# Latent attention on one core: the projection in three pieces, the rotation and the output turns placed among the maxima, two banks for the search

### What is the reference?

```python
def _L1_attn_ref(x, ...):            # x: 16 x 256 x 128, 16 heads of 8
    ct_q = x @ Wd_q_w + Wd_q_b       # latent, 64 wide
    qt_c = heads(ct_q @ Wu_q_w + Wu_q_b)
    qt_r = heads(_rope(ct_q @ Wq_r_w + Wq_r_b, cos, sin))
    query = qt_c + qt_r
    ct_kv = x @ Wd_kv_w + Wd_kv_b    # latent, 64 wide
    kt_c = heads(ct_kv @ Wu_k_w + Wu_k_b)
    kt_r = heads(_rope(x @ Wk_r_w + Wk_r_b, cos, sin))
    key = kt_c + kt_r
    value = heads(ct_kv @ Wu_v_w + Wu_v_b)
    attn = softmax(einsum('bhqd,bhkd->bhqk', query, key) / scale)
    out = einsum('bhqk,bhkd->bhqd', attn, value)
    return out.reshape(b, s, d_model) @ Wo_w + Wo_b
```

### Which lines change?

The projection of an element is in three functions: one for the two query products, one for the key product, both in bank 0, and one for the values, in bank 1. Query and key products stand at h = 9 and 11 of TensorE's order, the value product at h = 17. VectorE adds the query biases behind the fourth maximum, adds the key bias and makes the products of the rotation behind the eighth, and sums them behind the fourteenth. The search uses two banks (1 and 2) and runs at h = 8 to 15; the queries are turned at h = 6 instead of 5. The turns of the output of element b-1 stand at h = 10 and 12 instead of 2, its norm on VectorE behind the tenth maximum, and the buffer of the heads' output is doubled. The turns for the maxima rows share bank 0. The latent's steps stand two or three heads earlier.

```diff
-SEARCH_BANKS = (1, 2, 5)
-HALF_BANKS = (6, 0)
+SEARCH_BANKS = (1, 2)
+HALF_BANK = 0
...
-def at_project_pe(pe, p, b):
-
+def at_project_pe(pe, p, b, bank, n, cols, done):
+
+    r = slice(n * LATENT, (n + 1) * LATENT)
+    m = cols.stop - cols.start
+    for t in range(NB2):
+        ins = pe.matmul(bank[:, t * m:(t + 1) * m], p.at_c[r, t * P:(t + 1) * P], p.at_u[r, cols], start=True, stop=True)
+    ins.then_inc(done.sem, 1)
+
+
+def at_q_pe(pe, p, b):
+    pe.wait_ge(p.at_kr.sem, p.at_kr.at(b + 1))
+    at_project_pe(pe, p, b, p.bk[0], 0, slice(0, 2 * D), p.at_prp)
+
+
+def at_k_pe(pe, p, b):
+    pe.wait_ge(p.at_q.sem, p.at_q.at(NS1 * b + 2))
+    at_project_pe(pe, p, b, p.bk[0], 1, slice(0, D), p.at_prp)
+
+
+def at_v_pe(pe, p, b):
     pe.wait_ge(p.at_mx.sem, p.at_mx.at(NH * b))
-    for n in range(2):
-        r = slice(n * LATENT, (n + 1) * LATENT)
-        for t in range(NB2):
-            ins = pe.matmul(p.bk[1 + n][:, 2 * t * D:2 * (t + 1) * D], p.at_c[r, t * P:(t + 1) * P], p.at_u[r, :],
-                            start=True, stop=True)
-        ins.then_inc(p.at_prp.sem, 1)
+    at_project_pe(pe, p, b, p.bk[1], 1, slice(D, 2 * D), p.at_prp)
...
-def at_maxima_rows_pe(pe, p, b, half):
-
+def at_maxima_rows_pe(pe, p, b, half, more):
+
+    if half:
+        pe.wait_ge(p.at_q2.sem, p.at_q2.at(2 * b + 1))
+    elif more:
+        pe.wait_ge(p.at_q.sem, p.at_q.at(NS1 * (b + 1) + 3))
     pe.wait_ge(p.at_nm.sem, p.at_nm.at(4 * b + 2 * half + 2))
-    bank = p.bk[HALF_BANKS[half]]
+    bank = p.bk[HALF_BANK]
...
-    if f >= 3:
-        pe.wait_ge(p.at_mx.sem, p.at_mx.at(NH * b + f - 2))
+    if f >= 2:
+        pe.wait_ge(p.at_mx.sem, p.at_mx.at(NH * b + f - 1))
     for n in range(2):
         h = pair % HQ + HQ * (2 * (pair // HQ) + n)
         r = head_rows(h, NPROD)
-        ins = pe.matmul(p.bk[SEARCH_BANKS[f % 3]][:, n * S:(n + 1) * S], p.at_qT[r, h // HQ, t * P:(t + 1) * P],
+        ins = pe.matmul(p.bk[SEARCH_BANKS[f % 2]][:, n * S:(n + 1) * S], p.at_qT[r, h // HQ, t * P:(t + 1) * P],
...
-def at_out_turn_pe(pe, p, b):
-
-    if not isinstance(b, int) or b >= 1:
-        pe.wait_ge(p.at_x.sem, p.at_x.at(b))
-    pe.wait_ge(p.at_op.sem, p.at_op.at(2 * b + 2))
-    for t in range(NB2):
-        for q in range(NHQ):
-            ins = pe.transpose(p.bk[OUT_BANKS[t]][:, q * P:(q + 1) * P], p.at_o[:, q, t * P:(t + 1) * P], p.ident)
+def at_out_turn_pe(pe, p, b, par, t):
+
+    if t == 0:
+        if not isinstance(b, int) or b >= 1:
+            pe.wait_ge(p.at_x.sem, p.at_x.at(b))
+        pe.wait_ge(p.at_op.sem, p.at_op.at(2 * b + 2))
+    for q in range(NHQ):
+        ins = pe.transpose(p.bk[OUT_BANKS[t]][:, q * P:(q + 1) * P], p.at_o[:, par, q, t * P:(t + 1) * P], p.ident)
...
-            pe.wait_ge(p.at_kr.sem, p.at_kr.at(b + min(ahead, 1) + 1))
-            at_maxima_rows_pe(pe, p, b, 1)
-        if behind:
-            if h == 2:
-                at_out_turn_pe(pe, p, b - 1)
-            elif h == 6:
-                at_out_back_pe(pe, p, b - 1)
-            elif h == 8:
-                at_out_pe(pe, p, b - 1)
+            at_maxima_rows_pe(pe, p, b, 1, ahead >= 1)
         if ahead >= 1:
             if h == 3:
                 at_keys_pe(pe, p, b + 1)
-            elif h == 5:
+            elif h == 6:
                 at_queries_pe(pe, p, b + 1)
-            if 7 <= h < NH - 1:
-                for f in range(2 * (h - 7), 2 * (h - 6)):
+            if 8 <= h < NH:
+                for f in range(2 * (h - 8), 2 * (h - 7)):
                     at_search_pe(pe, p, b + 1, 1 - par, f)
-            if h == 12:
-                at_maxima_rows_pe(pe, p, b + 1, 0)
         if ahead >= 2:
-            if h == 4:
+            if h == 2:
                 pe.wait_ge(p.at_q2.sem, p.at_q2.at(2 * b + 2))
                 at_x_pe(pe, p, b + 2)
+            elif h == 4:
+                at_latent_pe(pe, p, b + 2)
             elif h == 7:
-                at_latent_pe(pe, p, b + 2)
+                at_kr_pe(pe, p, b + 2)
             elif h == 9:
-                at_kr_pe(pe, p, b + 2)
+                at_q_pe(pe, p, b + 2)
+            elif h == 11:
+                at_k_pe(pe, p, b + 2)
             elif h == NH + LAG - 1:
-                at_project_pe(pe, p, b + 2)
+                at_v_pe(pe, p, b + 2)
+        if h == 13 and ahead >= 1:
+            at_maxima_rows_pe(pe, p, b + 1, 0, ahead >= 2)
+        if behind:
+            if h == 10:
+                at_out_turn_pe(pe, p, b - 1, 1 - par, 0)
+            elif h == 12:
+                at_out_turn_pe(pe, p, b - 1, 1 - par, 1)
+            elif h == 14:
+                at_out_back_pe(pe, p, b - 1)
+            elif h == NH:
+                at_out_pe(pe, p, b - 1)
...
         if h == 7 + LAG:
-            at_heads_out_act(act, p, b, 0)
+            at_heads_out_act(act, p, b, par, 0)
         if ahead >= 1:
             if h == 2:
                 at_parts_act(act, p, b + 1)
             elif h == 4:
                 at_keys_act(act, p, b + 1, 1 - par)
-            elif h == 6:
+            elif h == 7:
                 at_queries_act(act, p, b + 1)
-            elif h == 12:
+            elif h == 13:
                 at_maxima_rows_act(act, p, b + 1, 0)
         if ahead >= 2:
-            if h == 5:
+            if h == 3:
                 at_x_act(act, p, b + 2)
+            elif h == 5:
+                at_latent_act(act, p, b + 2)
             elif h == 8:
-                at_latent_act(act, p, b + 2)
-            elif h == 10:
                 at_kr_act(act, p, b + 2)
-        if behind and h == 7:
+        if behind and h == 15:
             at_out_act(act, p, b - 1)
...
-def at_project_dve(dve, p, b, par):
+def at_part_dve(dve, p, b, m, dst, src, done):
+
+    dve.wait_ge(p.at_prp.sem, p.at_prp.at(done))
+    bias = p.at_b[:, m * D:(m + 1) * D].unsqueeze(1).to_broadcast([P, NB2, D])
+    if m == 3:
+        src, bias = (x.rearrange("p t (h d) -> p t h d", d=HD) for x in (src, bias))
+    dve.tensor_tensor(dst, src, bias, ALU.add).then_inc(p.at_q.sem, 1)
+
+
+def at_q_dve(dve, p, b):
+
+    src = p.bk[0][:].rearrange("p (t d) -> p t d", t=NB2)
+    at_part_dve(dve, p, b, 0, p.at_r[:, 0], src[:, :, 0:D], 3 * b + 1)
+    at_part_dve(dve, p, b, 1, p.at_s[:, 0], src[:, :, D:2 * D], 3 * b + 1)
+
+
+def at_k_dve(dve, p, b):
 
     n = NS1 * b
-    heads = "p t (h d) -> p t h d"
-    for m, dst in ((0, p.at_r[:, 0]), (1, p.at_s[:, 0]), (2, p.at_s[:, 1]), (3, p.at_v[:, par, :, :, 0:HD])):
-        dve.wait_ge(p.at_prp.sem, p.at_prp.at(2 * b + m // 2 + 1))
-        src = p.bk[1 + m // 2][:].rearrange("p (t d) -> p t d", t=NB2)[:, :, (m % 2) * D:(m % 2 + 1) * D]
-        bias = p.at_b[:, m * D:(m + 1) * D].unsqueeze(1).to_broadcast([P, NB2, D])
-        if m == 3:
-            src, bias = src.rearrange(heads, d=HD), bias.rearrange(heads, d=HD)
-        dve.tensor_tensor(dst, src, bias, ALU.add).then_inc(p.at_q.sem, 1)
+    at_part_dve(dve, p, b, 2, p.at_s[:, 1], p.bk[0][:, 0:S].rearrange("p (t d) -> p t d", t=NB2), 3 * b + 2)
     dve.wait_ge(p.at_kr.sem, p.at_kr.at(b + 1))
-    dve.wait_ge(p.at_q.sem, p.at_q.at(n + 4))
+    dve.wait_ge(p.at_q.sem, p.at_q.at(n + 3))
     r, t1, t2 = (x.rearrange("p w t d -> p w (t d)") for x in (p.at_r, p.at_t1, p.at_t2))
     pairs = "p w (i two) -> p w i two"
     rp, tp = r.rearrange(pairs, two=2), t2.rearrange(pairs, two=2)
@@ -1947,10 +1983,27 @@
     for k in range(2):
         sin = p.at_sin[:, k, :].unsqueeze(1).to_broadcast([P, 2, S // 2])
         dve.tensor_tensor(tp[:, :, :, k], rp[:, :, :, 1 - k], sin, ALU.mult).then_inc(p.at_q.sem, 1)
+
+
+def at_turned_dve(dve, p, b):
+
+    n = NS1 * b
+    t1, t2, plain = (x.rearrange("p w t d -> p w (t d)") for x in (p.at_t1, p.at_t2, p.at_s))
+    dve.wait_ge(p.at_q.sem, p.at_q.at(n + 6))
+    dve.tensor_tensor(t1, t1, t2, ALU.add).then_inc(p.at_q.sem, 1)
     dve.wait_ge(p.at_q.sem, p.at_q.at(n + 7))
-    dve.tensor_tensor(t1, t1, t2, ALU.add).then_inc(p.at_q.sem, 1)
-    dve.wait_ge(p.at_q.sem, p.at_q.at(n + 8))
-    dve.tensor_tensor(t1, t1, p.at_s.rearrange("p w t d -> p w (t d)"), ALU.add).then_inc(p.at_q.sem, 1)
+    dve.tensor_tensor(t1, t1, plain, ALU.add).then_inc(p.at_q.sem, 1)
+
+
+def at_v_dve(dve, p, b, par):
+    at_part_dve(dve, p, b, 3, p.at_v[:, par, :, :, 0:HD], p.bk[1][:, 0:S].rearrange("p (t d) -> p t d", t=NB2), 3 * b + 3)
+
+
+def at_project_dve(dve, p, b, par):
+    at_q_dve(dve, p, b)
+    at_k_dve(dve, p, b)
+    at_turned_dve(dve, p, b)
+    at_v_dve(dve, p, b, par)
...
         at_parts_dve(dve, p, b + 1)
     if ahead >= 2:
         ln_apply(dve, p, b + 2, p.xn[:, 0], P - 1, NB2)
+    if stats:
+        ln_stats(dve, p, b + 3, NB2)
+    if ahead >= 1:
+        at_searches_dve(dve, p, b + 1, range(0, 4))
+    if ahead >= 2:
+        at_q_dve(dve, p, b + 2)
+    if ahead >= 1:
+        at_searches_dve(dve, p, b + 1, range(4, 8))
+    if ahead >= 2:
+        at_k_dve(dve, p, b + 2)
+    if ahead >= 1:
```

(58 more changed lines are left out.)

### What did one profiled run look like?

How to read it: one execution, slowest core, us unless ns; L and a number is a source line. 1 busy time by engine, 2 the same in 40 slices (tenths; PEclk the granted TensorE clock), 3 DMA queues, 4 the chain that set the end, 5 groups by cost and what they waited for, 6 DMA issues and landing times.

```text
span 2022.8 us, 36939 instructions
## 1 busy us (share of the span) xinstructions
PE 1665.5 (82%) x10156; PEld 1284.1 (63%) x10157; DVE 1242.6 (61%) x3919; ACT 691.6 (34%) x1295; POOL 585.2 (29%) x947
## 2 busy tenths in 40 slices
PE   2767995799954399929999987888888887999997
PEld 2556994455533399918888874444554544888886
DVE  2554886455644478847777645666666663666664
ACT  0114552222210155503333313545545553333331
POOL 2661776566427546752312010000000000000000
PEclk9558997889965599959999986989999996999999
DMA  5111212000001112120000000000000000000001
GB/s 209 36 38 53 63 52 96 22 21 21 10 8 44 59 51 60 46 72 12 21 10 14 7 0 1 1 1 0 0 0 0 0 0 1 1 0 0 0 1 42
DMA packets 61927, 54.32 MB, mean 27 GB/s; under 512 B 8595, under 2 KB 55060, under 8 KB 61461
## 3 DMA queue, kind: packets, MB, share of 16 engines
q1 hardware_dynamic: 52214, 34.46, 5.5%
q0 software_dynamic: 8192, 16.79, 2.9%
q10 hardware_dynamic: 1440, 2.10, 0.3%
HBM read 31.82 MB, written 21.50 MB: 26 GB/s over the span
## 4 chain that ended last, share of the span: by engine, by line
PE 64%; DVE 10%; POOL 10%; issue 9%; ACT 2%; DMA 2%; POOLq 1%; SPq 1%; DVEq 1%; ACTq 0%
PE bk L1021 10%; PE bk L582 6%; PE bk L988 5%; PE bk L990 5%; PE bk L989 5%; PE bk L1720 5%; POOL xs L368 4%; PE bk L575 3%; PE bk L1693 3%; PE bk L1707 2%; PE bk L999 2%; DVE sb_sc L1975 2%; PE bk L1644 2%; PE bk L564 2%; PE bk L566 2%
## 5 line engine op out<-in xcount | busy, mean ns | idle before, releaser
L112 POOL TENSOR_TENSOR sb_ln_ve<-sb_ln_mv,sb_eps 128x2 f32<-128x2 f32 (+1 forms) x48 | 9.4, 195 | 927.5 <-DVE sb_ln_mv L104 927.5
L1077 ACT ACTIVATE sb_sb_<-bk 128x512 f32<-128x512 f32 x224 | 133.9, 598 | 368.1 <-PE bk L990 362.7
L1021 PEld LDWEIGHTS bk<-sb_wd,sb_sc 128*128 128x128 f32 (+1 forms) x1792 | 233.8, 191 | 19.6
L1975 DVE TENSOR_REDUCE sb_sc<-bk 128x2 f32<-128x512 f32 x256 | 162.0, 686 | 131.9 <-PE bk L1693 131.7
L1021 PE MATMUL bk<-sb_wd,sb_sc 128*128 128x128 f32 (+1 forms) x1792 | 235.2, 275 | 0.0
L1135 DVE TENSOR_TENSOR sb_sb_<-sb_sb_,bk 128x512 f32<-128x512 f32 x176 | 120.8, 686 | 131.0 <-PE bk L999 128.4
L1883 ACT ACTIVATE sb_sa<-bk 128x512 f32<-128x512 f32 x256 | 149.0, 598 | 139.3 <-PE bk L1707 137.8
L1138 DVE TENSOR_TENSOR sb_sc<-sb_sb_,bk 128x512 f32<-128x512 f32 x224 | 153.7, 686 | 43.8 <-PE bk L990 36.8
L582 PE MATMUL bk<-sb_w2c,sb_sb_ 128*128 x1152 | 152.2, 275 | 0.0
L368 POOL DMA_INDIRECT xs<-sb_xn,sb_send_row x128 | 128.7, 1005 | 80.2 <-DVE sb_send_row L357 43.9
L1720 PE MATMUL bk<-sb_sa,sb_sb_ 128*32 128x256 f32 x1024 | 151.3, 419 | 0.0
(11 more groups left out here) (295 smaller groups left out, 3524.1 us busy)
## 6 DMA issues: line engine op xcount, KB each, us to landing
sb_sc<-xs SPq DMA_DIRECT2D x144, 64.0 KB, 1.9
ys<-sb_sc SPq DMA_DIRECT2D x36, 256.0 KB, 2.3
xs<-sb_xn,sb_send_row POOLq DMA_INDIRECT x128, 2.2
out<-sb_X SPq DMA_DIRECT2D x1, 2048.0 KB, 8.7
sb_sa<-w SPq DMA_DIRECT2D x1, 1792.0 KB, 12.7
sb_sc<-w SPq DMA_DIRECT2D x1, 1792.0 KB, 17.4
sb_sa<-w_gu SPq DMA_DIRECT2D x1, 1760.0 KB, 6.8
xs<-sb_zeros SPq DMA_DIRECT2D x24, 64.0 KB, 1.6
```

The costliest lines, as they stand in the source:

```text
L1021: ins = pe.matmul(bank[:, j * P:(j + 1) * P], p.hT[0:m, c % HRING, j * P:(j + 1) * P], p.wd[0:m, c * D:(c + 1) * D], start=(c in (0, NRC) ...
L1077: act.activation(p.sg[0:m, c % 2, :], p.bk[c % 2][0:m, :], ACT.Silu).then_inc(p.silu_d.sem, 1)
L1975: dve.tensor_reduce(p.at_m[:, t, :].rearrange("p (q r) -> p q r", r=HQ)[:, q:q + 2, pair % HQ], p.bk[SEARCH_BANKS[f % 3]][:].rearrange("p ...
```

### What were the times without the change?

| | |
|---|---|
| median of 3 runs | 2023.24 us (2023.08 to 2023.84) |
| the profiled execution: its time, its span | 2024.56 us, 2022.8 us |
| busy over the span | TensorE 1665.5 us (82%), VectorE 1242.6 (61%), ScalarE 691.6 (34%), GpSimd 585.2 (29%) |
| 60 us in mid-attention (1420 to 1480) | TensorE 49.63 us, VectorE 39.61, ScalarE 31.30, granted clock 0.97 |
| 60 us near its start (1240 to 1300) | TensorE 50.97 us, VectorE 34.88, ScalarE 30.31, granted clock 0.86 |
| chain that ended last, share of the span | TensorE 64%, VectorE 10%, GpSimd 10%, issue 9% |

### Did it help?

| | before | changed |
|---|---|---|
| median | 2023.54 us (2013.35 to 2031.63, 10 runs) | 2148.74 us (2142.46 to 2167.85, 10 runs) |
| the profiled execution: its time, its span | 2024.56 us, 2022.8 us | 2152.38 us, 2150.6 us |
| granted clock over the span | 0.874 | 0.821 |

What follows compares the result with a forecast made beforehand. The chain through TensorE and VectorE was taken to set the attention's period of about 29.7 us; 2.7 us more and 2.2 less gave 0.5 per element, 6 us over thirteen, so 2029 us, range 2011 to 2044.

Steps and rivals of the forecast that it cites:

- the sum: Latent attention, per element: maxima part 2.7 us longer, first part 2.2 us shorter, together 0.5 us more.
- Two banks: Search among the maxima: with two banks TensorE can't run ahead, so TensorE and VectorE wait in turn, about 1.3 us more.
- Queries and search one head later: Part before the first maximum: behind further scores and values, costing 1.4 us (1.06 for values, 0.4 for scores).
- The part of an element with its sixteen maxima: From first to last maximum: 15.3 us before, VectorE work rising to 16.7 us, 18 us with waits.
- the part from there to the next element's first maximum: Project, rotate, split, turn keys and queries: 14.4 us before, 2.2 us off, about 12.2 left.
- the period of the kernel before: Latent attention, one element: about 29.7 us, set by the chain through both engines, neither of them full.
- The other side: Maxima part: VectorE's additions only fill 3.8 us of idling, each element gains 0.7 us, kernel 2014 us; chance of faster 0.33.

### Why was the prediction wrong?

It said that the changed kernel would take 2029 us, 6 more; it took 2148.74, 125 more.

**The main cause is TensorE's clock.** In ten of twelve elements of mid-attention (one element is one of the sixteen inputs, the period of the pipeline) the granted clock was 0.94 to 1.00 before, in the other two 0.79 and 0.89; in the changed kernel it was 0.63 to 0.85. Of a mean element of 37.6 us TensorE spent 22.6 at 1.2 GHz, against 2.8 of 29.3 before, and a straight line through the elements gives 0.34 us for each us at that level, in both kernels. In the profiled executions the fifteen elements from the first split (VectorE's splitting of the rotated rows, once an element) to the last grew by 117 us: by this line about 24 by the schedule itself (1.6 an element), and about 93 by the clock; most of what is left lies in the last element. That the low clock costs so much is shown within single runs: with 32 extra turns of the identity in each element's search, eight elements took 34.1 to 34.3 us at the full clock and others up to 51.4 us at 0.60, by the same instructions. The price of a low us isn't one number: pairs of elements with the same instructions give 0.33 to 0.42, and lines through the elements of the other runs 0.17 to 0.42, so the 93 us are an estimate.

**Two parts of the change bring the clock down, each by itself.** TensorE's search, the first pass of scores, writes to PSUM banks that VectorE reads. The kernel before with two search banks instead of three, and nothing else, took 2091.22 us (12.8 us of an element at the lower clock); with the changed order of the latent's steps, the queries, the search and the maxima rows, and nothing else, it took 2090.89 us (17.9). They are 67 and 63 us above what the kernel before took beside them. That the two together, 130 us, are about the 125 of the whole change isn't shown to be more than a likeness of numbers: three banks in the changed kernel, with the output at its old places, took 2106.84 us against 2142.45 with two, a gain of 36 and not 67, and the order alone wasn't put back in the changed kernel. Putting the output back gave 6 us, no more than the spread of the runs. Putting products and rotation back behind the maxima cost 20, but with new waits of its own for bank 0, so what these parts cost in the changed kernel stays open.

**The step that failed** is the sum, "the sum is 0.5 us more per element": all its terms were taken at the clock that the kernel before had there (0.97 over 60 us), as if a change of order could not change the clock. Two of its terms met just the parts that did. Two banks were to cost 1.3 us an element in waits; taken alone they cost 4.5 (33.8 against 29.3). Queries and search one head later were to cost 1.4; the kernel before with that order, the latent's steps moved with it, took 4.8 more (34.1). It can't be read off the busy share either: in the changed kernel TensorE was counted busy for 38.38 of 40.0 us at 0.63, before for 23.33 of 28.2 us at 1.00. Of the nineteen falls of the clock from the first split of the changed kernel on, sixteen came 0.9 to 8.0 us after the first maximum of an element, in the first half of the search, and all but one of these left it low for 13.7 to 30.7 us. The Trainium skill, "TensorE: Matmul & The Clock Gate", section "A second HAM failure mode: psum-queue depth-cycling", tells of a kernel that cycles through PSUM banks in each iteration, where brief idle times between groups of matmuls make the clock swing between its two levels. The two-bank run agrees as to the outcome (0.84 and 0.76 instead of 0.94 and 1.00), but not as to the idle time: over 350 us of the attention TensorE idled 57.7 us before at 0.95, 43.2 with two banks at 0.81, and 21.0 in the changed kernel at 0.71. The same page of the Trainium skill, section "What's actually happening", found only two levels of the clock gate in the kernels measured there; the traces here agree, their stretches are all at 0.50 or 1.00.

**The terms of the sum, for the schedule alone.** The part of an element with its sixteen maxima was forecast at 18 us and the part from there to the next element's first maximum at 12.2. In the changed kernel's shortest element they took 18.9 and 13.7, with low clock in both. One element of the changed kernel with sixteen idle turns added ran wholly at the full clock; less the 2.2 us of those turns its parts come to about 17.5 and 12.3, an estimate that bears the forecast out. What was off is the other side: 29.7 us was taken as the period of the kernel before, but its elements took 28.2 and 29.8 in turn, the longer ones with 3.4 us of low clock. At the full clock the schedule costs about 1.6 us an element where 0.5 was forecast.

**The other side** of the forecast, VectorE's additions merely filling its idle time, didn't happen: VectorE waited 240.6 us ahead of its maxima, against 131.9 before.

What stays open is why the clock falls. Waits for a maximum aren't enough: the kernel before has waits of 0.77 us in its search too, and held the full clock through them. A search left thin, with the 128-row matmuls of the latent's steps taken out from among its 24-row ones, is only argued, and one run speaks against it: putting the output's 128x128 turns back out of the search lowered the time at the low clock from 22.6 to 17.9 us of an element. In the changed order it also isn't parted whether the latent's steps or the later search does it. Moving the search and the queries alone one head earlier in the changed kernel took 2177.73 us, so it isn't simply the later head; the latent's steps weren't moved alone.

### What carries over to other kernels?

Where a TensorE-led loop holds its clock with idle time to spare, price a new order of its work at both clocks. Giving up a PSUM bank and reordering the steps around the narrow matmuls were each enough here to bring the clock down. After the change, compare the granted clock of one period before comparing any wait; where two periods have the same instructions and differ in length, look at the clock first. Take the period before at the full clock too, and not from one element that happened to lose some. Adding idle work to hold the clock up didn't pay here in two tries (2178 us, and 2182 to 2219, against 2149).

### What did the runs show of the hardware?

With the same instructions an element could go either way within one run: 33.5 us at 0.85 and 40.0 at 0.63 in the changed kernel, 34.1 at 1.00 and 51.2 at 0.60 with filler in each step. In the last of these TensorE was counted busy for 50.67 of 51.2 us, 128x128 turns among its work, and the clock was low for 41 of them. In the changed kernel it was low from 1481.0 to 1511.7 us while TensorE was counted busy for 30.4 of those 30.7 us. The kernel before, which idled most, held the clock best (57.7 us of 350 idle at 0.95, against 21.0 at 0.71). In the kernel before with two banks the elements took 33.0 and 35.3 us in turn, in steady alternation, as the kernel before did with 28.2 and 29.8.
